# Four row groups for each spread: another layout of stack and coefficients in a state-space kernel

**Profiler page.** One profiled execution on the slowest core, in us unless ns is written; L12 is line 12 of the kernel. 1 busy time (PEld: TensorE's weight loads), 2 busy tenths in 40 slices (PEclk: granted clock), 3 DMA queues, 4 the chain that ended last, 5 costly groups with the idle time before them and its releaser, 6 DMA issues. The chain is left out here.

```text
span 4888.5 us, 93741 instructions
## 1 busy us (share of the span) xinstructions
PE 4757.0 (97%) x27759; PEld 2961.4 (61%) x27759; DVE 3631.4 (74%) x4913; ACT 2955.7 (60%) x7734; POOL 3267.4 (67%) x2739
## 2 busy tenths in 40 slices
PE   5999999999999999999999999999999999999999
PEld 4666666666666666666666666666666666666665
DVE  2777777777777777777777777777777777777776
ACT  5656655665665566566556656655665665566565
POOL 4666666666666666666666666666666666666666
PEclk7999999999999999999999999999999999999999
DMA  2121112212212211211122122122112211211221
GB/s 96 67 81 67 67 70 76 69 62 82 71 62 75 76 64 67 80 68 67 69 78 69 62 82 71 62 74 76 64 67 79 70 67 68 78 69 62 82 71 63
DMA packets 192412, 348.00 MB, mean 71 GB/s; under 512 B 33280, under 2 KB 99840, under 8 KB 192272
## 3 DMA queue, kind: packets, MB, share of 16 engines
q1 hardware_dynamic: 192400, 347.86, 20.3%
HBM read 111.01 MB, written 33.82 MB: 30 GB/s over the span
## 5 line engine op out<-in xcount | busy, mean ns | idle before, releaser
L955 DVE CUSTOM_DVE_ANT_0 st<-px,st,lim 128x1024 f32<-128x1024 f32 x2032 | 2635.9, 1339 | 744.3 <-PE px L427 487.3
L773 POOL TENSOR_TENSOR tap<-tap,later 128x512 f32<-128x512 f32 x786 | 1023.4, 1302 | 52.1 <-ACT later L593 10.8
L360 PE MATMUL wb<-xt,win 128*128 128x256 f32 x4192 | 996.7, 386 | 14.0 <-ACT later L593 12.5
L441 PE MATMUL py<-st,lhc 128*32 128x512 f32 x8208 | 986.9, 598 | 1.7 <-DVE yt_lo L970 1.7
L360 PEld LDWEIGHTS wb<-xt,win 128*128 128x128 f32 x4192 | 769.8, 191 | 151.7 <-issue 48.3
L427 PE MATMUL px<-stack,cf 32*128 32x512 f32 x4096 | 749.6, 443 | 61.9 <-DVE st L955 47.2
L593 ACT ACTIVATE later<-wb,wc 128x256 f32<-128x256 f32 x1572 | 646.3, 502 | 0.0
L427 PEld LDWEIGHTS px<-stack,cf 32*128 32x128 f32 x4096 | 302.9, 183 | 411.2 <-DVE st L955 246.1
L441 PEld LDWEIGHTS py<-st,lhc 128*32 128x32 f32 x8208 | 214.0, 109 | 497.3 <-issue 491.6
L782 POOL TENSOR_TENSOR nmean<-sums 128x1 f32<-128x1 f32 x129 | 24.9, 193 | 721.5 <-ACT xn L609 721.5
L798 POOL TENSOR_TENSOR xn<-xn,grow 128x1024 f32<-128x1024 f32 x129 | 307.3, 2382 | 294.8 <-ACT xn L620 294.8
(11 more groups left out here) (106 smaller groups left out, 7029.0 us busy)
## 6 DMA issues: line engine op xcount, KB each, us to landing
stack<-xhi SPq DMA_DIRECT2D x1032, 128.0 KB, 2.0
stack<-xn SPq DMA_DIRECT2D x516, 128.0 KB, 2.0
xt<-in_xT SPq DMA_DIRECT2D x66, 512.0 KB, 4.0
res<-in_xtok SPq DMA_DIRECT2D x129, 256.0 KB, 2.6
out<-res SPq DMA_DIRECT2D x129, 256.0 KB, 2.3
sg<-in_xT SPq DMA_DIRECT2D x128, 256.0 KB, 3.0
win<-in_w_in SPq DMA_DIRECT2D x1, 2048.0 KB, 7.9
st<-in_w_out SPq DMA_DIRECT2D x1, 2048.0 KB, 12.8
```

The lines of the kernel that those rows point to most:

```text
L360: mm = nc.tensor.matmul(wb[bank][:, part * CH:(part + 1) * CH], win[:, kd, blk * P:(blk + 1) * P], xt[:, kd, :], start=(kd == 0), stop=(kd ...
L441: mm = nc.tensor.matmul(py[g * BSET:(g + 1) * BSET, h * HALF:(h + 1) * HALF], lhc[p][:, g, t, :], state(t, g)[:, h * HALF:(h + 1) * HALF], ...
L773: nc.gpsimd.tensor_tensor(acc, acc, later[q % 2][tap - 1][:, :, :, 0:n].rearrange("p k n x -> p (k n) x"), ALU.add)\
L955: nc.vector._custom_dve(ADD_SAT, out=state(t, g), in0=px[i % 2][:], in1=before, s0=lim[p][:, 0, col:col + 1], s1=lim[p][:, 1, col:col + 1] ...
```

**Timings so far.**

| what | value |
|---|---|
| time, median of three | 4888.41 us |
| profiled execution: its time, its span | 4890.35 us, 4888.5 us |
| TensorE products busy | 4757.0 us (97%) |
| VectorE busy | 3631.4 us (74%) |
| GpSimd busy | 3267.4 us (67%) |
| ScalarE busy | 2955.7 us (60%) |
| mean granted TensorE clock | 0.994 |
| `px<-stack,cf` (L427): products, busy, mean | 4096, 749.6 us, 443 ns |
| transfers into `stack`: from `xhi`, from `xn` | 1032 and 516, 128 KB each, 2.0 us to land |

**Task.**

```python
xr, gate = jnp.split(x @ W_in.T, 2, axis=-1)
xc = silu(conv4(xr + t_emb[:, None, :]) + b_conv)        # causal, by channel
xn = layernorm(xc) * ln_g + ln_b
Bm, Cm, dt = jnp.split(xn @ W_xproj.T, 3, axis=-1)
Ad = 1.0 + jnp.tanh(dt @ W_dt.T + b_dt) * 0.01 * -jnp.tanh(A_log)
Bd = Bm * jnp.minimum(norm(xn), 1.0)
h = jnp.clip(h * ad[:, :, None] + bd[:, :, None] * xt[:, None, :], -10.0, 10.0)   # each step
yt = jnp.einsum('bd,bdh->bh', ct, h)
out = x + ((y + D * xn) * silu(gate)) @ W_out.T
```

**Modification.**

`stack` and `cf` are laid out so that the column half h goes by row group: rows 64h + 32i hold the half h of group 2q + i. The four products of a spread then use four row groups, where two used each of two. `wd` holds each coefficient twice, once for each half; its turn is eight transposes and two copies instead of four and one, in two uses of a bank, and `cf` is one buffer, not two. The transfers into `stack` are cut by q and h: 32 a tile, where there were 12. ScalarE rounds the high part right after the second squares.

```diff
-        stack = sb("stack", [P, TS, DI], F32R)
+        stack = sb("stack", [P, TS, 2, HALF], F32R)
-        wd = sb("wd", [P, TS, NG * NB, 4], F32R)
-        cf = [sb(f"cf{p}", [P, TS, P], F32R) for p in range(2)]
+        wd = sb("wd", [P, TS, 2, 2, 2 * NB, 4], F32R)
+        cf = sb("cf", [P, TS, 2, P], F32R)
...
-                for part in (0, 2):
-                    stack_part(U, t, part, xhi[:].bitcast(F32))
+                high_parts(U, t)
+            def high_parts(U, t):
+                for q in range(2):
+                    for h in range(2):
+                        src = xhi[64 * q + t:64 * q + 64:TS, h * HALF:(h + 1) * HALF].bitcast(F32)
+                        sp.dma_start(st32[64 * h:64 * h + 64:2, t, q, :], src.unsqueeze(1).to_broadcast([2 * NB, 2, HALF]))\
+                            .then_inc(stacked[t], 16)
+            def low_parts(U, t, src):
+                for q in range(2):
+                    for h in range(2):
+                        sp.dma_start(st32[64 * h + 1:64 * h + 64:4, t, q, :],
+                                     src[64 * q + t:64 * q + 64:TS, h * HALF:(h + 1) * HALF]).then_inc(stacked[t], 16)
...
+            def turn_wd(half, j, c):
+                pe.wait_ge(*vacant(f"wt{half}.{j}", c))
+                for i in range(4):
+                    t, q = 2 * half + i // 2, i % 2
...
-                for h in range(2):
-                    for i in range(2):
-                        rows = slice(32 * (g0 + i), 32 * (g0 + i) + 32)
-                        mm = nc.tensor.matmul(px[i][:, h * HALF:(h + 1) * HALF], cf[p][rows, t, :],
-                                              stack[rows, t, h * HALF:(h + 1) * HALF], start=True, stop=True,
-                                              tile_position=(32 * (g0 + i), 0))
-                        if h == 1:
-                            mm.then_inc(x_done, 1)
+                for i in range(2):
+                    for h in range(2):
+                        rows = slice(64 * h + 32 * i, 64 * h + 32 * i + 32)
+                        mm = nc.tensor.matmul(px[i][:, h * HALF:(h + 1) * HALF], cf[rows, t, q, :], stack[rows, t, q, :],
+                                              start=True, stop=True, tile_position=(64 * h + 32 * i, 0))
+                    mm.then_inc(x_done, 1)
...
-                        turn_wd(U, j, c)
+                        turn_wd(0, j, c)
                         gate(1, 1, KD, T, j, c)
+                        turn_wd(1, j, c)
...
                         square(U, 1 - j)
+                        high_part(U, 1 - j)
                         tanh_dt(U, j, c)
                         expand(U)
                         scale_taps(f"xrB.{j}", q + 1, f, c)
                         copy_out(T, j, j, c)
-                        high_part(U, 1 - j)
                         silu_gate(0, T, j, c)
                         high_coefs(U, j, c)
-                        copy_coefs(U, 1 - j, j, c)
+                        copy_coefs(0, U, j, c)
...
                         silu_gate(1, T, j, c)
+                        copy_coefs(1, U, j, c)
```

More of the change, by code:

```diff
@@ L51 @@
     0: ["tr0", "xp", "ou", "ga0", "ga1"],
-    1: ["tr1", "xrA", "xrB", "sm", "wt"],
+    1: ["tr1", "xrA", "xrB", "sm", "wt0", "wt1"],
 }
@@ L217, in build @@
         STORED0 = 16
+        STACKED = 16 * 8
         def state(t, g):
@@ L249, in build @@
         block = ctx.enter_context(nc.Block())
+        st32 = stack[:].bitcast(F32)
         @block.sync
@@ L267, in load_gate @@
                 sp.dma_start(xg, xT[c][:, :, t * P:(t + 1) * P]).then_inc(xg_loaded, 16)
-            def stack_part(U, t, part, src):
-                st32 = stack[:].bitcast(F32)
-                sp.dma_start(st32[part:P:4, t, :], src[t:P:TS, :]).then_inc(stacked[t], 16)
             def stack_high(U, t):
@@ L289, in stack_first @@
                 for t in range(TS - 1):
-                    stack_part(U, t, 1, xn[p])
+                    low_parts(U, t, xn[p])
             def stack_last(U, p):
                 stack_high(U, TS - 1)
-                stack_part(U, TS - 1, 1, xn[p])
+                low_parts(U, TS - 1, xn[p])
             def load_temb(s):
@@ L323, in _ @@
             for t in range(TS):
-                for part in (0, 2):
-                    stack_part(0, t, part, xhi[:].bitcast(F32))
+                high_parts(0, t)
             sp.wait_ge(lo_done, 1)
             for t in range(TS):
-                stack_part(0, t, 1, xn[0])
+                low_parts(0, t, xn[0])
             with sp.Fori(0, SETS) as s:
@@ L406, in turn_coefs, with spread @@
                 mm.then_inc(bank_ready[bank], 1)
-            def turn_wd(U, j, c):
-                bank, _ = bank_use(f"wt.{j}", c)
+            def turn_wd(half, j, c):
+                bank, _ = bank_use(f"wt{half}.{j}", c)
                 ps = wb[bank]
-                pe.wait_ge(*vacant(f"wt.{j}", c))
-                for t in range(TS):
-                    mm = nc.tensor.transpose(ps[:, t * P:(t + 1) * P], wd[:, t, :, :].bitcast(F32).rearrange("p n c -> p (n c)"), idn[:])
+                pe.wait_ge(*vacant(f"wt{half}.{j}", c))
+                for i in range(4):
+                    t, q = 2 * half + i // 2, i % 2
+                    part = wd[:, t, q, :, :, :].bitcast(F32).rearrange("p h n c -> p (h n c)")
+                    mm = nc.tensor.transpose(ps[:, i * P:(i + 1) * P], part, idn[:])
                 mm.then_inc(bank_ready[bank], 1)
-            def spread(T, m, p, ready):
-                t, g0 = m // 2, 2 * (m % 2)
-                if m == 0:
+            def spread(T, m, ready):
+                t, q = m // 2, m % 2
+                if ready is not None:
                     pe.wait_ge(*ready)
-                if g0 == 0:
-                    pe.wait_ge(stacked[t], 48 * (T + 1))
+                if q == 0:
+                    pe.wait_ge(stacked[t], STACKED * (T + 1))
                 pe.wait_ge(clip_done, ITEMS * T + 2 * m + CLIP0)
-                for h in range(2):
-                    for i in range(2):
-                        rows = slice(32 * (g0 + i), 32 * (g0 + i) + 32)
-                        mm = nc.tensor.matmul(px[i][:, h * HALF:(h + 1) * HALF], cf[p][rows, t, :],
-                                              stack[rows, t, h * HALF:(h + 1) * HALF], start=True, stop=True,
-                                              tile_position=(32 * (g0 + i), 0))
-                        if h == 1:
-                            mm.then_inc(x_done, 1)
+                for i in range(2):
[4 more added lines that the diff above has]
+                    mm.then_inc(x_done, 1)
             def contract(T, t, p):
@@ L494, in _ @@
             turn_wd(0, 1, None)
+            turn_wd(1, 1, None)
             pe.wait_ge(clip_done, CLIP0)
@@ L511, in _ @@
                         jb, cb = half_before(j, c)
-                        spread(T, 0, j, read_out(f"wt.{jb}", cb))
+                        spread(T, 0, read_out(f"wt0.{jb}", cb))
                         contract(T - 1, TS - 1, 1 - j)
@@ L515, in _ @@
                         turn_xc(1, U, 1 - j, j, c)
-                        spread(T, 1, j, None)
+                        spread(T, 1, None)
                         project_bcd(0, U, 1 - j, j, c)
@@ L522, in _ @@
                         input_blocks(f"xrA.{j}", q, 1, f, c)
-                        spread(T, 2, j, None)
+                        spread(T, 2, None)
                         contract(T, 0, j)
@@ L526, in _ @@
                         project_out(1, T, j, c)
-                        spread(T, 3, j, None)
+                        spread(T, 3, None)
                         input_blocks(f"xrB.{j}", q + 1, 0, f, c)
                         input_blocks(f"xrB.{j}", q + 1, 1, f, c)
-                        spread(T, 4, j, None)
+                        spread(T, 4, read_out(f"wt1.{jb}", cb))
                         contract(T, 1, j)
@@ L537, in _ @@
                             turn_coefs(U, j, c)
-                        spread(T, 5, j, None)
+                        spread(T, 5, None)
                         gate(0, 0, KD, T, j, c)
-                        spread(T, 6, j, None)
+                        spread(T, 6, None)
                         contract(T, 2, j)
                         gate(1, 0, 1, T, j, c)
-                        spread(T, 7, j, None)
-                        turn_wd(U, j, c)
+                        spread(T, 7, None)
+                        turn_wd(0, j, c)
                         gate(1, 1, KD, T, j, c)
+                        turn_wd(1, j, c)
             contract(TILES - 1, TS - 1, 1)
@@ L614, in square_deviations @@
                 for t in range(TS):
-                    act.wait_ge(stacked[t], 48 * U)
+                    act.wait_ge(stacked[t], STACKED * U)
                 nc.scalar.activation(xhi[:].bitcast(F32), xn[p][:], ACT.Square, bias=nmean[:], accum_out=ssq[:]).then_inc(ssq_done, 1)
@@ L675, in high_coefs, with copy_coefs @@
```

(24 more changed lines are left out.)

**After the run.** Slower: a run takes 1.8% more time than it did.

The kernel after takes 4977.6 us (median of four runs, 4976.1 to 4977.9) where the kernel before takes 4889.45 us in the same comparison: a ratio of 1.0179, 95% interval 1.0166 to 1.0191. It is slower by 88 us, 0.69 us a tile.

The account below looks back on a forecast made before the run. TensorE, busy 97% of the span, was taken as the bound. Spreads' 1.1 us a tile less transposes gave 0.85, less 0.1 for loads 0.75; times 128, about 95 us saved: 4792 us, range 4700 to 4880.

Parts of the forecast that it names:

- Four row groups run in one turn: TensorE's spreads: four products in own row groups take one turn, not two; start to next start about 0.45 us, not 0.67.
- Five spreads in eight reach the end, less the transposes, 0.85 us a tile: Of 1.8 us a tile saved in TensorE's spreads, 1.1 reaches the end; less added coefficient transposes, net some 0.85 us.
- the 0.26 us left of them in my sum: TensorE's coefficient transposes, four to eight a tile: 0.41 us more, about 0.15 hidden in an idle gap before the next tile.
- five in eight: Share of spread savings reaching the end, 1.1 us: products on the state wait for a chain that doesn't shorten.
- the 0.21 us that I had read: TensorE's idle time before the products on the state, waiting for the low half of the turned output.
- 1 to 2 us too late, most of it slack, deduct 0.1 us: Stack loads land 1 to 2 us too late for ScalarE's next squares; mostly slack, costing 0.1 us a tile.
- the 19 us: SyncE queue time for 32 stack loads a tile at 0.6 us each, instead of 7 us for 12.
- The way to be slower that I named: Four row groups overlap no more than two, loads delay squares and turned output 0.5 us, transposes stay: 4960 us; slower 0.15.

**Why the prediction was wrong.**

**The main cause: the loads, at 0.62 us each on one queue.** The change cuts the loads into the stack from 12 to 32 a tile. The queue of SyncE issues them one after the other: twelve of 32 KB took 7.48 us, about as much apiece as six of 128 KB in the kernel before (3.66 us). 24 of the 32 stand in the queue behind the sixth of the tile's eight spreads, for which the first of these must wait (four high parts of the third step, twelve low parts, eight loads of the last step): 24 x 0.62 = 14.9 us, where all 12 took 7.3 us before. In one tile of the kernel before, the sixth spread, the last load and the squares stood so (start, duration in us):

```profile
1804.67 0.73 PE L427 MATMUL px<-stack,cf 32*128 32x512 f32 x4
...
1814.63 0.59 SPq L272 DMA_DIRECT2D stack<-xn  x1
...
1821.49 1.15 ACT L616 ACTIVATE xhi<-xn,nmean 128x1024 f32<-128x1024 f32 x1 [0.78 <-POOL nmean L784]
```

With the 2.0 us to land, the last load was there at 1816.6, 12.0 us after the sixth spread's start and 4.9 us ahead of the squares. In a tile of the kernel after it is there 18.2 us after that spread's start (1797.72 to 1815.90, when the squares start): 6.2 us later, which the 4.9 us don't hold; the mean that the squares also need is ready 1.1 us sooner after that spread than before (15.5 us, not 16.6). ScalarE's first squares stood waiting for the loads 363 us in 127 tiles, 2.86 us each. They are written over `xhi`, the source of the high parts, but their wait counts the loads of the low parts too, which read `xn`; the one that ended it in this tile was such a load. When the squares were given another place, with their wait for the loads moved to the second squares, and nothing else was changed, the kernel took 4766.7 us where it takes 4977.6 us with the change as made: the wait costs 211 us. Of these, 181 are idle time of TensorE (346.1 to 165.4 us) and 30 its own busy time (4630.0 to 4599.9 us).

**"Four row groups run in one turn": right.** I had expected 0.45 us from a spread's start to the next start instead of 0.67 us; it is 0.43 us, less by 0.24 us, about one 512-column product (0.23 us). "Different tiles can execute LdWeights and Matmul in parallel", says the Trainium skill, "TensorEngine Tiling (Array Packing)", section "Key Properties"; the traces agree, 0.73 us for four products in two row groups and 0.50 us in four.

**"Five spreads in eight reach the end, less the transposes, 0.85 us a tile": the sum was right within 15%, by luck.** With the wait for the loads gone the kernel is 124 us faster than before (4890.7 to 4766.7), 0.97 us a tile. But its terms came out otherwise: the spreads take 234 us less of TensorE's time, 1.83 us a tile, which is all eight; the added transposes take 78 us more, 0.61 us a tile and not the 0.26 us left of them in my sum; TensorE's idle time grows by 34 us (131.5 to 165.4), 0.26 us a tile. The reason for "five in eight", that the products on the state wait for the turned output, does not hold either: the 0.21 us that I had read stands before 8 of these groups of products in the whole kernel before (1.7 us in all), and it is 3.3 us in all with the squares freed.

**"1 to 2 us too late, most of it slack, deduct 0.1 us": this is the step that failed.** I had priced a load rightly (0.6 us) and added up the 19 us, but took the slack for granted, and that is the term that was mis-sized. Of the 2.86 us a tile that the squares waited, they wait 0.57 us for their mean when no load is in the way, so the loads were 2.3 us late. The rounding of the turned output stands behind the squares in ScalarE's order, and with the squares on time it waits only 0.63 us for TensorE: that was all the slack on this way. What is left, 1.66 us a tile, came through, not 0.1 us; the freed squares gave 211 / 128 = 1.65 us. With eight loads a tile left out the same two waits are 0.78 and 0.36 us, which leaves 1.72 us, and that kernel is 1.74 us a tile faster than the one with all 32. Two other waits grow as well: VectorE waits 238.7 us in all for the deviation (71.8 us with the squares freed), and TensorE 36.4 us (6.7 us) before turning the coefficients.

**The way to be slower that I named (four row groups overlap no more than two, the loads hold up the squares by 0.5 us, 4960 us) had the wrong condition.** Its own terms, 0.5 us and 0.26 us for the transposes, give 4985 us, so its nearness to the 4977.6 us measured shows nothing. The four row groups did overlap, and the queue did it alone: with the old layout, and the loads cut into the same 32 a tile, the kernel took 4965.5 us, 76 us more than without the cut (4889.5 us). With the new layout and eight loads a tile left out it took 4754.7 us.

**The early high part costs nothing:** put into the kernel before by itself it gave 4889.5 us against 4890.7 us. It isn't needed for the slowdown. How much later the loads of the kernel after would be without it wasn't tried.

**What to carry to other kernels.**

When a change cuts one transfer into several, add up the queue's time for each in the order in which it issues them, from the event that lets the first go to the wait that needs the last, and compare that with the slack of that wait; the queue's average load (here about half of a tile, 20 of 39 us) doesn't show it. Then ask what stands behind that wait on the same engine: a scratch result written over the source of a transfer ties an early, cheap operation to the transfer's end, and another place for it gave 211 us here. Look also at which transfers the wait counts. In the tile of the kernel after whose squares start at 1815.90, the last load from `xhi` was issued at about 1811.45 and, with 1.9 us to land, was there at about 1813.4, by an estimate from the rows of the queue; the mean was there at 1813.20. So a wait for the loads from `xhi` alone would hardly have held up the squares; this wasn't tried, and what else relies on the wait wasn't looked into. A gain on the bounding engine also shortens the slack of everything that doesn't get faster with it: the kernel with 32 loads and long spreads (4965 us) and the one with 32 loads and short spreads (4978 us) are nearly the same, and the squares wait longer for the loads in the second (363 us to 318 us).

**What was not expected of the hardware.**

A load from SBUF into SBUF takes the queue about the same time at 128 KB (3.66 / 6 = 0.61 us), 64 KB (2.50 / 4 = 0.62 us) and 32 KB (7.48 / 12 = 0.62 us), while loads of 512 KB (`xt`) and 256 KB (`res`) from HBM took 0.34 and 0.35 us of it, and the gate's 256 KB in pieces of 512 bytes 0.64 us. The Trainium skill, "DMA: Bandwidth & Descriptors", section "Issuing engines are not separate DMA queues", calls the time to initiate a transfer "usually small relative to the DMA itself". Here it isn't: 0.62 us against 1.8 us to landing, and with 32 in a row it is the issue that counts.

The wait also cost TensorE a little of its clock. The row of the products on the state after the longer of two idle times in the kernel after, and the stretches behind both (window in us; busy times; the column after POOL's is the granted clock):

```profile
2425.79 3.31 PE L453 MATMUL py<-st,lhc 128*32 128x512 f32 x16 [3.08 <-DVE yt_lo L991]
...
1820.40:1822.40 2.00, 1.94 (x17) 0.50 (x17) 2.00 (x3) 1.97 (x5) 1.62 (x1) 1.00 0.00 0
2425.79:2429.10 3.31, 3.31 (x17) 0.66 (x17) 2.45 (x2) 3.28 (x9) 2.92 (x2) 0.57 0.00 0
```

After 1.54 us of idling the sixteen products on the state ran at the full clock, in 1.92 us. After 3.08 us of idling, at the start of a new set of sequences, they took 3.31 us at a granted clock of 0.57, that is mostly at the lower of its two levels, 1.2 GHz. In the whole kernel it is little: the products on the state are busy for 996.9 us, where it is 986.9 us with the squares freed.
